# Moving two small VectorE operands into PSUM and adding unread TensorE products, in a fused delta-rule layer

### Which function is being tuned?

```python
# attention: 16 heads of 8 features, a sequential delta rule over the tokens
x = rmsnorm(hidden, ln1)
q = l2norm(silu(x @ Wq)); k = l2norm(silu(x @ Wk)); v = silu(x @ Wv); beta = sigmoid(x @ Wb)
def step(Sm, (qi, ki, vi, bi)):              # Sm: 8x8 per sequence and head
    Sk = einsum('bhkv,bhk->bhv', Sm, ki)
    Sm = Sm + bi * ki[..., :, None] * (vi - Sk)[..., None, :]
    return Sm, einsum('bhkv,bhk->bhv', Sm, qi)
h = hidden + o @ Wo
y = rmsnorm(h, ln2)
a = layernorm(hidden + h + silu(y @ Wg) * (y @ Wu) @ Wd)
# linear layer on fp8-rounded activations, weights already fp8 values
out = layernorm(a + fp8_round(clip(a)) @ W8.T + bias)
```

### Which lines change?

`nu`, the reduction's result, and a copy of `keep`, the mask that the scan multiplies with, now lie in PSUM bank 1; the copy is made once by VectorE. The gate products of both halves share one bank, and the second half waits until ScalarE has read the first. TensorE gets `fill`: before six kinds of its stages it issues a fixed number of bfloat16 products of 128 by 128 by 512 into a bank that the stage is about to overwrite; nothing reads them, and they stand ahead of the stage's own wait. There are 144. All four order tables are new; of them only the new table of fills is shown.

```diff
+PE_FILLS = (
+    "keys.0*3 keys.1*2 keys.2*20 read.0*29 wo.0*8 yT.0*26 read.1*11 wo.1*7 read.2*6 yT.1*5 xq.0*2 yT.2*1 read.3*6 "
+    "yT.3*7 read.4*2 xq.2*3 wo.4*2 yT.4*3 read.5*1 "
+)
...
-        nu, zero_state = sb("nu", [P, C, V2]), sb("zero_state", [P, GS])
+        zero_state = sb("zero_state", [P, GS])
...
-        ps_gate, ps_up = (banks[6], banks[1]), banks[7]
+        ps_gate, ps_up, ps_scan = banks[6], banks[7], banks[1]
...
+        nu = ps_scan[:, 0:C * V2].rearrange("p (i v) -> p i v", v=V2)
+        kept = ps_scan[:, 4 * C * V2:4 * C * V2 + GS * SLOT]
...
+            def fill(stage, s, bank):
+
+                n = fills.get((stage, s), 0)
+                if n:
+                    pe.wait_ge(ssx_ok, NSEG)
+                for _ in range(n):
+                    mm(bank[:], x_squares[:, 0, :], x_squares[:, 0:4, :].rearrange("p m d -> p (m d)"),
+                       start=True, stop=True)
...
             def select_read_out(s):
 
-                pe.wait_ge(osum_ok[s], TQ)
                 if s == 0:
                     pe.wait_ge(u_ok, TQ)
                 take("transposed", (oT_ok, s + 1))
+                fill("read", s, banks[5])
+                pe.wait_ge(osum_ok[s], TQ)
...
-                elif s > 0:
-                    pe.wait_ge(silu_ok, 2 * (s - 1) + half + 1)
-                for bank, weights in ((ps_gate[half], wg), (ps_up, wu)):
+                else:
+                    pe.wait_ge(silu_ok, 2 * s + half)
+                for bank, weights in ((ps_gate, wg), (ps_up, wu)):
...
+            def keep_beside_sums():
+                dve.wait_ge(consts_in, 16)
+                dve.wait_ge(qkvb_ok, 8)
+                V.tensor_copy(kept, keep).then_inc(keep_ok, 1)
+                yield
...
-                V.tensor_reduce(nu[:], w, AX_X, ALU.add).then_inc(scan_ok, 1)
+                V.tensor_reduce(nu, w, AX_X, ALU.add).then_inc(scan_ok, 1)
...
-                   nu[:].rearrange("p i v -> p v i").unsqueeze(2).broadcast_to(shape),
+                   nu.rearrange("p i v -> p v i").unsqueeze(2).broadcast_to(shape),
                    rows_kb.unsqueeze(1).broadcast_to(shape), ALU.mult).then_inc(scan_ok, 1)
...
-                V.tensor_tensor_scan(states[s % 2][:, at].rearrange("p g i -> p (g i)"), keep,
+                V.tensor_tensor_scan(states[s % 2][:, at].rearrange("p g i -> p (g i)"), kept,
                                      d[:].rearrange("p g i -> p (g i)"), 0.0, ALU.mult, ALU.add).then_inc(scan_ok, 1)
```

More of the change, by code:

```diff
@@ L150, in unroll, with unroll_counts @@
         yield from [(name, int(index))] * int(steps or 1)
+def unroll_counts(table):
+    for token in table.split():
+        which, _, count = token.partition("*")
+        name, _, index = which.partition(".")
+        yield (name, int(index)), int(count or 1)
 def weave(order, streams):
@@ L267, in build @@
         u_ok, scan_ok, copy_ok, osel_ok = (sem(n) for n in ("u_ok", "scan_ok", "copy_ok", "osel_ok"))
+        keep_ok = sem("keep_ok")
         oT_ok, wo_ok, ssh_ok, rsh_ok, h_ok = (sem(n) for n in ("oT_ok", "wo_ok", "ssh_ok", "rsh_ok", "h_ok"))
@@ L470, in _ @@
             released = {}
+            fills = dict(unroll_counts(PE_FILLS))
             def take(bank, *until):
@@ L500, in key_sums @@
             def key_sums(s):
-                pe.wait_ge(prod_ok[s], 1)
                 if s == 0:
@@ L505, in key_sums @@
                     pe.wait_ge(coef_ok, s)
+                fill("keys", s, banks[0])
+                pe.wait_ge(prod_ok[s], 1)
                 for e in range(DK):
@@ L560, in attention_out @@
                 n = SEG_TILES[s]
-                pe.wait_ge(pack2_in, 16)
-                pe.wait_ge(oT_ok, s + 1)
                 if s == 0:
@@ L565, in attention_out @@
                 take("h", (h_ok, s + 1), (y_ok, s + 1))
+                fill("wo", s, banks[2])
+                pe.wait_ge(pack2_in, 16)
+                pe.wait_ge(oT_ok, s + 1)
                 add(cols(ps_h, s), xa[:, seg_x(s), :], True)
@@ L573, in transposed_y @@
             def transposed_y(s):
+                take("transposed", (yT_ok, s + 1))
+                fill("yT", s, banks[5])
                 pe.wait_ge(y_ok, s + 1)
-                take("transposed", (yT_ok, s + 1))
                 transposes(ps_yT, y[s % 2], SEG_TILES[s], ident, ytr_ok)
@@ L634, in transposed_xq @@
             def transposed_xq(s):
+                take("h", (xqT_ok, s + 1))
+                fill("xq", s, banks[2])
                 pe.wait_ge(xq_ok, s + 1)
-                take("h", (xqT_ok, s + 1))
                 transposes(ps_xq, xq[s % 2], SEG_TILES[s], identh[:], xqtr_ok)
@@ L841, in silu_gate @@
                 w = slice(0, FC // 2 * SEG_TILES[s] * P)
-                activation(gate[:, half, w], ps_gate[half][:, w], ACT.Silu).then_inc(silu_ok, 1)
+                activation(gate[:, half, w], ps_gate[:, w], ACT.Silu).then_inc(silu_ok, 1)
                 yield
@@ L1072, in scan @@
                 base = scanned(n)
+                if n == 0:
+                    dve.wait_ge(keep_ok, 1)
                 if at % lane_chunks(s) == 0:
@@ L1232, in _ @@
             streams.append(("solve", 0, solve(dve, tt, did, after, 0)))
+            streams.append(("keep", 0, keep_beside_sums()))
             streams += [("scan", n, scan(n)) for n in range(SCAN_CHUNKS)]
```

### Where does the old version spend its time?

One profiled execution on the slowest core, in us unless ns is written; L12 is line 12 of the kernel. 1 busy time (PEld: TensorE's weight loads), 2 busy tenths in 40 slices (PEclk: granted clock), 3 DMA queues, 4 the chain that ended last, 5 costly groups with the idle time before them and its releaser, 6 DMA issues.

```text
span 228.8 us, 3943 instructions; the slowest of 8 cores (223.4 to 228.8 us)
## 1 busy us (share of the span) xinstructions
PE 146.2 (64%) x708; PEld 130.3 (57%) x708; DVE 163.2 (71%) x531; ACT 65.6 (29%) x252; POOL 103.4 (45%) x201
## 2 busy tenths in 40 slices
PE   0366888925002998404999495983585899876820
PEld 0244668924002998304999494972385798764720
DVE  1142857558998788788888888888888884875653
ACT  4375361051110211221111134242234324244310
POOL 0041065395886002788435478577447543501100
PEclk9999998555555555555555557589589555997965
DMA  5932332014219210003800000600033000000000
GB/s 109 283 117 46 82 79 56 17 32 91 77 15 202 64 23 0 0 1 61 208 17 17 3 0 0 142 3 6 3 48 111 0 7 11 3 0 27 24 11 13
DMA packets 14185, 11.49 MB, mean 50 GB/s; under 512 B 7536, under 2 KB 12656, under 8 KB 14160
## 3 DMA queue, kind: packets, MB, share of 16 engines
q1 hardware_dynamic: 10080, 9.78, 18.3%
q10 hardware_dynamic: 3888, 1.26, 2.3%
q0 software_dynamic: 192, 0.20, 0.3%
HBM read 2.64 MB, written 0.52 MB: 14 GB/s over the span
## 4 chain that ended last, share of the span: by engine, by line
PE 40%; DVE 28%; issue 16%; ACT 5%; POOL 4%; DMA 2%; ACTq 2%; DVEq 2%; SPq 1%; POOLq 0%
PE bank L549 14%; PE bank L592 6%; DVE ws L1084 6%; DVE states L1105 6%; PE bank L507 5%; DVE dn L1095 5%; PE bank L495 5%; DVE nu L1091 3%; DMA xa<-x 2%; PE bank L533 2%; PE bank L557 2%; PE bank L617 2%; PE bank L480 1%; POOL pprod L389 1%; ACTq L782 1%
## 5 line engine op out<-in xcount | busy, mean ns | idle before, releaser
L549 PE MATMUL bank<-osum,cs 128*128 128x64 f32 (+1 forms) x232 | 47.7, 393 | 28.5 <-DVE osum L424 28.4
L549 PEld LDWEIGHTS bank<-osum,cs 128*128 128x128 f32 x232 | 47.3, 308 | 30.3 <-issue 29.9
L1105 DVE TENSOR_TENSOR_SCAN states<-cs,dn 128x144 f32<-128x144 f32 x64 | 37.1, 580 | 13.1 <-ACT dn L800 6.2
L800 ACT ACTIVATE dn<-states 128x16 f32<-128x16 f32 x63 | 14.6, 231 | 78.9 <-DVE states L1105 76.7
L1084 DVE TENSOR_TENSOR ws<-kwq,states 128x128 f32<-128x128 f32 x63 | 27.2, 431 | 4.4 <-ACT ws L773 0.8
L424 POOL TENSOR_TENSOR qs<-states,kwq 128x256 f32<-128x256 f32 (+1 forms) x30 | 17.9, 612 | 25.4 <-DVE states L1105 25.4
L1095 DVE TENSOR_TENSOR dn<-nu,kwq 128x128 f32<-128x128 f32 x64 | 24.7, 385 | 4.2
L407 POOL TENSOR_TENSOR solve_tmp<-pair,rows 128x192 f32<-128x192 f32 (+10 forms) x35 | 19.6, 560 | 13.2 <-ACT pair L754 9.2
L1091 DVE TENSOR_REDUCE nu<-ws 128x16 f32<-128x144 f32 x64 | 19.2, 300 | 5.2 <-DVE ws L1084 0.5
L411 POOL TENSOR_TENSOR rows<-rows,solve_tmp 128x192 f32<-128x192 f32 (+10 forms) x35 | 19.7, 562 | 4.3 <-POOL solve_tmp L407 0.4
L507 PE MATMUL bank<-pprod,w1s 128*128 128x56 f32 (+1 forms) x96 | 18.7, 371 | 4.5 <-POOL pprod L389 4.5
(11 more groups left out here) (136 smaller groups left out, 243.0 us busy)
## 6 DMA issues: line engine op xcount, KB each, us to landing
kwq<-rows SPq DMA_DIRECT2D x8, 384.0 KB, 6.4
kwq<-rows SPq DMA_DIRECT2D x12, 192.0 KB, 3.8
raw<-qkvb SPq DMA_DIRECT2D x16, 64.0 KB, 2.5
w2s<-pack SPq DMA_DIRECT2D x1, 961.5 KB, 9.0
cs<-consts SPq DMA_DIRECT2D x1, 841.5 KB, 6.9
raw<-qkvb SPq DMA_DIRECT2D x26, 32.0 KB, 2.1
w1s<-pack ACTq DMA_DIRECT2D x1, 264.5 KB, 3.4
xa<-x SPq DMA_DIRECT2D x4, 64.0 KB, 4.2
```

The lines of the kernel that those rows point to most:

```text
L549: last = mm(dst, select[:, b, v, :], osum_of(s)[:, k, v].rearrange("p (m t) -> p m t", t=TT), start=(v == 0 and k == 0), stop=(v == V2 - 1 ...
L1105: V.tensor_tensor_scan(states[s % 2][:, at].rearrange("p g i -> p (g i)"), keep, d[:].rearrange("p g i -> p (g i)"), 0.0, ALU.mult, ALU.ad ...
```

### How fast was the old version?

| what | before |
|---|---|
| median of the runs | 228.81 us |
| the profiled execution's own time | 230.35 us |
| its span, slowest core | 228.8 us |
| spans of the 8 cores | 223.4 to 228.8 us |
| VectorE busy | 163.2 us (71%) |
| TensorE busy | 146.2 us (64%) |
| GpSimd busy | 103.4 us (45%) |
| ScalarE busy | 65.6 us (29%) |
| mean granted TensorE clock of the slowest core | 0.680 |

### What happened to the run time?

Run time went down by 5.7%.

The changed kernel takes 215.66 us (median of 3 runs, 214.26 to 217.01) against 228.81 us: a ratio of 0.9426, 95% interval 0.9318 to 0.9535. The profiled execution took 217.01 us, with a span of 215.4 us on the slowest of its cores (210.2 to 215.4 us).

The account below looks back on a forecast made before the run. The prediction took VectorE's recurrence to bound the kernel from about 57 to 198 us. From 228.8 us it took 14 for PSUM operands, gave back 4, and took 3 for TensorE's clock: about 216 us, range 207 to 224.

Parts of the forecast that it names:

- The recurrence on VectorE sets the pace: From about 57 to 198 us, VectorE's 64 sequential chunks of four dependent instructions set the pace, with VectorE busy over 80%.
- The saving on the two instructions: dn and the scan, in 64 chunks, run at bare times with nu and the mask in PSUM: 14.0 us saved.
- The 4 us given back: In VectorE's recurrence, ws meets GpSimd more often and PSUM may lengthen a step: 4 us of the saving lost.
- The way to slower: Each chunk's three PSUM accesses cost 0.1 us more than SBUF: 19 us against 14 saved, giving 234 us; slower 0.08.
- TensorE's clock, 3 us: Unread products keep TensorE's clock up; its 10 us at half clock, 180 to 190 us, become 5; counted as 3.

### Why was the prediction right, and where a step of it failed?

The main cause is the place of `nu` and the mask. In the kernel before, `dn` and the scan read both operands from SBUF and were held up by GpSimd; with one operand in PSUM they are not. On the eight cores of the kernel before, 167 of 512 `dn` and 174 of 512 scans took over 15% longer than their medians of 292 and 458 ns. Every one of them began inside a GpSimd instruction and ended a fixed time behind that one's end: 144 to 155 ns for `dn`, 309 to 320 ns for the scan. (87 and 133 more began inside one and were not stretched, most of them in its last 0.2 us.) In the changed kernel 275 and 276 began inside one and none was stretched: the longest took 293 and 459 ns.

On the slowest core, with the whole change the scan's mean fell from 580 to 454 ns and its longest case from 1164 to 458 ns, at an unchanged median (458 and 456); `dn` fell from 385 to 291 ns, its longest from 984 to 293. With only the two operands put back in SBUF, unread products and tables kept, the kernel took 228.23 us against 215.66, as slow as before (229.07 us in the same series). With the two operands moved and nothing else but the gate bank that makes room, it took 220.32 us against 230.05. With the mask alone in PSUM and `nu` in SBUF, the scan kept its 454 ns and `dn` rose to 352, at 219.97 us.

The Trainium skill, "SBUF — State Buffer", sections "Who interferes with whom" and "Summary: rules for kernel authors", says that a VectorE instruction with two SBUF inputs contends with a GpSimd instruction that reads SBUF, that one with at most one SBUF input (outside the two-port modes) does not, and that the later of the two waits for the whole of the other. By that rule, the traces agree: every long `dn` and scan went when one input left SBUF, and the `ws` product, whose inputs stayed, still takes up to 1.11 us where its median is 0.38.

Point by point:

- The recurrence on VectorE sets the pace, with the whole saving on the path: right in the main. From the first to the last scan the cores' mean fell from 156.5 to 142.2 us, 14.3 us, while the part behind it went from 27.9 to 27.3. But on all eight cores of the kernel before, the chain of work that ended last (followed back from the last instruction, at each step to what released it) runs for 13.89 us through the 64 products of TensorE's first read-out, at half clock (granted 0.50). On the slowest core (start us, us, what):

```profile
73.15 13.89 PE bank L549 x64
87.04 3.51 PE bank L507 x16
```

Behind it ScalarE's copy of the state came late. The next scan waited some 0.9 us for it on five of the eight cores before, and 0.9 to 1.5 us on all eight with the PSUM operands alone: a small part of the saving went there.

- The saving on the two instructions, forecast as 64 times (117 + 101) ns or 14.0 us, measured 64 times (126 + 94) or 14.1.
- The 4 us given back, because `ws` would meet GpSimd more and PSUM might lengthen a step: right in kind and close in size. With the PSUM operands alone the two instructions saved 64 times (124 + 95) ns or 14.0 us on the slowest core; `ws` took 2.4 us more in all (431 to 469 ns), the reduction 0.6, and the idle time ahead of the four groups 2.1 (26.9 to 29.0). That leaves 8.9; the measured time fell 9.7, the mean of the eight cores' spans 8.6 (225.6 to 217.0, over all runs), and the forecast for this part was 10.
- The way to slower, 0.1 us more for each of the three PSUM accesses of a chunk: it did not happen. The reduction took 307 ns writing PSUM against 300 writing SBUF, and the medians of `dn` (292 ns) and the scan are the same from either memory. The Trainium skill, "VectorE: DVE Perf Modes", section "The TRN2 errata — SBUF-src ops pay a fixed extra latency per instruction", lists 120 fixed cycles with a PSUM source against 58 with an SBUF source; as an estimate from that page, if one PSUM input were enough for the higher figure, 62 cycles at its 0.96 GHz would add 65 ns to each `dn` and scan. The traces show none of it, and the measurement decides.
- TensorE's clock, 3 us: this step failed, and that its size came out near is luck. It was read from ten microseconds, 180 to 190, in which TensorE was busy throughout at half clock and which at full clock would be 5. That row was of the slowest core alone. The same stretch of another core of the kernel before, and then of the slowest (busy us of each engine, granted clock last but two):

```profile
core 1: us, PE busy (x) PEld busy (x) DVE busy (x) ACT busy (x) POOL busy (x), PEclk, DMA share, GB/s
180.00:200.00 20.00, 15.93 (x108) 13.82 (x107) 16.84 (x63) 8.00 (x28) 8.77 (x21) 0.94 0.03 6
```

```profile
core 2: us, PE busy (x) PEld busy (x) DVE busy (x) ACT busy (x) POOL busy (x), PEclk, DMA share, GB/s
180.00:200.00 20.00, 19.16 (x84) 16.50 (x83) 14.57 (x56) 6.65 (x23) 9.87 (x24) 0.63 0.03 6
```

The seven other cores were granted 0.93 to 1.00 there already, and the changed kernel without the unread products was too (1.00 at 180 to 190 us on its slowest core). What the products gave was in the chunks: without them the first to last scan took 144.4 us, with them 142.2, and the tail 27.4 and 27.3. On the slowest core of the kernel before, the half clock may have cost something in that execution (159.7 us from the first to the last scan, against 155.4 to 157.1 on the others). Over its 26 runs beside the experiments the 16 cores that were granted under 0.70 ended at 227.8 us in the mean, the others at 225.4, and in 11 runs such a core was the slowest; no run took the clock of that core up by itself. The products raised the clock in every kernel that had them, but the time clearly fell only beside both other parts: with the old tables 220.23 us with them and 220.32 without (in two series); with the operands in SBUF 228.23 with them and 227.40 without; with both other parts 215.66 and 219.47. The last gain is the least certain, as the ratios 0.9426 (0.9318 to 0.9535) and 0.9584 (0.9525 to 0.9643) just touch; in the mean of the eight cores' spans it is 1.4 us (213.5 to 212.1).

- The new tables had no term in the sum. With the old ones, PSUM operands and products kept, the kernel took 220.23 us, 4.6 more than with the new. They shorten the first to last scan by some 4 us (156.5 to 152.4 without the other parts, 148.5 to 144.4 with the PSUM operands) and start the first scan some 2 us later; the mean of the cores' spans over all runs fell 3.5 us in both cases, and the products are not needed for it. What went is a wait: with the old order VectorE stood idle three times between 45 and 59 us, 5.3 to 6.8 us in all on each core, for something that came late in ScalarE's stream; with the new order it never stood idle for over 0.5 us there. Before the first of the three ScalarE had itself waited 6.7 to 7.0 us, for TensorE's projections. The three on core 0 of the kernel before:

```profile
46.88 0.73 DVE L1105 TENSOR_TENSOR_SCAN states<-cs,dn 128x144 f32<-128x144 f32 x1 [3.69 <-ACT dn L800]
48.80 0.59 DVE L1059 TENSOR_REDUCE ss<-sq 128x32 f32<-128x256 f32 x1 [1.18 <-ACT sq L739]
...
57.10 0.51 DVE L1084 TENSOR_TENSOR ws<-kwq,states 128x128 f32<-128x128 f32 x1 [0.77 <-ACT ws L773]
```

So 216 us was met by the right main term and, by luck, by a last part that came from the tables and the products together (some 4.7 us, 220.32 to 215.66 in two series, where 3 were counted), not from the stretch it was read from.

What stays open: how much of the 3.8 us for the products is more than one late core, and what the shared gate bank costs, as no run had the PSUM operands without it.

### What carries over to other kernels?

Where an instruction's longest case is far above its median and the other engine is busy at those moments, look for a shared path before shortening the instruction; for VectorE beside GpSimd, one operand moved to PSUM was enough, and a constant copied there once was the larger half (121 of 174 ns a chunk, by the kernel with both operands put back; 8.3 of 12.6 us, by the one with the mask alone in PSUM). What is saved is partly collected by the next instruction that still shares the path, so price that too. Read a clock row on all cores before building a term on it: the slowest core's row need not be what the kernel does. And before counting a saving in full, look which stretches of the chain that ended last belong to another engine.

### What did the runs show of the hardware?

A scan with its mask in PSUM costs what it does from SBUF: 436 to 458 ns, against 444 ns for the shortest and 458 for the median before.

The 64 float32 products of the first read-out took 7.25 us on two cores and 11.39 to 13.89 on the other six in one execution of the changed kernel, by what came just ahead of them. TensorE's timeline on core 0 and on core 7:

```profile
57.58 9.01 PE L502 MATMUL bank<-x_squares 128*128 128x512 bf16 x29 [1.98 <-ACT ws L805]
66.42 7.25 PE L578 MATMUL bank<-osum,cs 128*128 128x64 f32 x64
```

```profile
58.34 6.42 PE L502 MATMUL bank<-x_squares 128*128 128x512 bf16 x29 [1.99 <-ACT ws L805]
67.13 13.89 PE L578 MATMUL bank<-osum,cs 128*128 128x64 f32 x64 [2.37 <-DVE osum L441]
```

Where the 29 unread products ran partly at half clock (9.01 us) they reached up to the real ones, which then ran at full clock; where they ran at full clock (6.42 us) they ended early, TensorE stood idle for 2.37 us, and the real ones ran at half clock (granted 0.50 from 67.2 to 80.7 us on core 7), at almost twice the time. Six cores had such a gap, of 2.32 to 2.58 us. With the old tables all eight had one, of 3.0 to 3.4 us, and the 64 products took 13.9 us on each: there the unread ones gained nothing at this place. With `nu` alone back in SBUF the gap was 0.8 us at most, and they took 7.33 us on all eight. So a fixed number of such products held the clock on some cores and not on others, and their own length depends on the clock.

What this costs shows in VectorE's waits. Behind the read-out it waited for ScalarE's copies of the state, which stand behind TensorE's work (us in total, times, longest; 70 to 98 us, core 0 and then core 7):

```profile
DVE states L1145 <- ACT dn L832: 1.4, 1, 1.4
```

```profile
DVE states L1145 <- ACT dn L832: 3.8, 2, 2.0
```

On the four cores where the 64 products took 7.25 to 11.58 us the wait was 1.4 to 2.2 us, on the four with 13.89 it was 3.6 to 3.9. The unread products can also stand in the way: on core 7, eight of them at half clock are 3.30 us of the chain that ended last.
